# Four graph layers: mask and maximum of the second layer fused per head, and its work put in another order

**Profile.** One profiled execution on the slowest core, in us unless ns is written; L12 is line 12 of the kernel. 1 busy time (PEld: TensorE's weight loads), 2 busy tenths in 40 slices (PEclk: granted clock), 3 DMA queues, 4 the chain that ended last, 5 costly groups with the idle time before them and its releaser, 6 DMA issues.

```text
span 816.9 us, 18855 instructions
## 1 busy us (share of the span) xinstructions
PE 719.8 (88%) x6545; PEld 641.3 (79%) x6545; DVE 671.3 (82%) x1309; ACT 529.0 (65%) x870; POOL 505.1 (62%) x480
## 2 busy tenths in 40 slices
PE   5999999999689999999999999998788788767997
PEld 4888888888478888888888888887766677656997
DVE  4667667666768999999999999999399999968884
ACT  2745554554267777777777777787477778754662
POOL 1632323232278888889988888888255555546983
PEclk9999999999779999999999999999899999999999
DMA  7440000000000000000000000000000000001333
GB/s 223 154 148 32 0 0 0 0 0 0 2 1 2 1 0 0 0 0 0 0 0 0 0 0 0 0 0 0 1 1 0 0 0 0 0 1 53 123 108 128
DMA packets 20915, 19.97 MB, mean 24 GB/s; under 512 B 1696, under 2 KB 20768, under 8 KB 20896
## 3 DMA queue, kind: packets, MB, share of 16 engines
q1 hardware_dynamic: 20896, 19.73, 7.3%
HBM read 11.34 MB, written 8.39 MB: 24 GB/s over the span
## 4 chain that ended last, share of the span: by engine, by line
PE 47%; issue 22%; DVE 16%; ACT 6%; POOL 6%; DMA 2%; SPq 1%; DVEq 0%; POOLq 0%; ACTq 0%
PE ps L241 14%; PE ps L333 12%; PE ps L373 6%; PE ps L362 5%; DVE h_lo L691 4%; PE ps L465 3%; PE ps L523 3%; POOL rstd L1105 2%; DVE xs L791 2%; PE ps L386 2%; DVE st L567 2%; ACT h_t L880 2%; ACT h_hi L884 2%; PE ps L256 2%; DMA xs<-in_x_dram 2%
## 5 line engine op out<-in xcount | busy, mean ns | idle before, releaser
L1149 POOL TENSOR_TENSOR pr<-wstage,mx 128x1024 f32<-128x1024 f32 x64 | 120.9, 1900 | 42.6 <-DVE mx L686 42.6
L1156 POOL TENSOR_TENSOR pr<-pr,rinv 128x1024 f32<-128x1024 f32 x64 | 120.1, 1899 | 7.2 <-DVE rinv L702 7.2
L874 ACT ACTIVATE xn<-xs,nmr,rstd 128x256 f32 (+1 forms) x192 | 99.2, 590 | 7.0 <-POOL nmr L1108 7.0
L678 DVE TENSOR_TENSOR wstage<-ps,maskb 128x1024 f32<-128x1024 f32 x64 | 76.2, 1212 | 23.2 <-PE ps L362 23.2
L567 DVE BATCH_NORM_STATS2 st<-xs 128x6 f32 (+1 forms) x256 | 89.4, 411 | 4.8 <-DMA xs<-in_x_dram 4.1
L1100 POOL TENSOR_TENSOR veps<-mv,eps_c 128x4 f32<-128x4 f32 x64 | 25.6, 400 | 105.8 <-DVE mv L574 105.8
L927 ACT ACTIVATE pr<-pr 128x1024 f32<-128x1024 f32 x64 | 67.7, 1060 | 20.6 <-POOL pr L1149 20.5
L922 ACT ACTIVATE pr_t<-ps 128x512 f32<-128x512 f32 x128 | 69.5, 597 | 16.4 <-PE ps L373 16.4
L686 DVE TENSOR_REDUCE mx<-wstage 128x8 f32<-128x1024 f32 x64 | 76.2, 1211 | 0.6
L695 DVE TENSOR_REDUCE sums<-pr 128x8 f32<-128x1024 f32 x64 | 75.1, 1194 | 0.0
L373 PE MATMUL ps<-ident,pr 128*128 128x128 f32 x512 | 69.9, 280 | 3.5 <-POOL pr L1156 1.9
(11 more groups left out here) (154 smaller groups left out, 2048.0 us busy)
## 6 DMA issues: line engine op xcount, KB each, us to landing
xs<-in_x_dram SPq DMA_DIRECT2D x16, 512.0 KB, 3.4
out_dram<-xs SPq DMA_DIRECT2D x15, 512.0 KB, 3.0
out_dram<-xs SPq DMA_DIRECT2D x2, 256.0 KB, 2.2
wq<-in_L_gnn_Wq_dram SPq DMA_DIRECT2D x1, 256.0 KB, 3.6
wk<-in_L_gnn_Wk_dram SPq DMA_DIRECT2D x1, 256.0 KB, 3.9
wv<-in_L_gnn_Wv_dram SPq DMA_DIRECT2D x1, 256.0 KB, 3.9
w_o<-in_L_gnn_Wo_dram SPq DMA_DIRECT2D x1, 256.0 KB, 5.5
wstage<-in_L_gnn_Wq_dram SPq DMA_DIRECT2D x1, 256.0 KB, 5.7
```

Source lines behind the costliest of these rows:

```text
L678: dve.tensor_tensor(sc[:, b2], ps[:, 0:R, b2 * C * N:(b2 + 1) * C * N].rearrange("p r (f n) -> p r f n", f=C), maskb[:].unsqueeze(1).unsqu ...
L874: i = act.activation(xn[:, b, :], xg(g, b, 1), ACT.Identity, bias=nmr[:, 0, b:b + 1], scale=rstd[:, 0, b:b + 1])
L1149: pool.tensor_tensor(pr[:, half, b2].rearrange("p r f n -> p (r f) n"), sc[:, b2].rearrange("p r f n -> p (r f) n"), bcol(mx[:, b2, :], N) ...
L1156: pool.tensor_tensor(t, t, bcol(rinv[:, 2 * half + b2, :], N), ALU.mult).then_inc(S("prob_ready"), 1)
```

**Timings so far.**

| what | value |
| --- | --- |
| time, median of 3 | 817.18 us (817.05 to 818.64) |
| profiled execution, its own time and its span | 818.7 us, span 816.9 us |
| busy over the span | PE 719.8, DVE 671.3, ACT 529.0, POOL 505.1 us |
| busy in 400 to 460 us (second layer) | PE 56.47, DVE 55.45, ACT 46.67, POOL 51.45 of 60 us |
| one round of the second layer (h_lo on the chain starts at 451.71 and 473.62) | 21.91 us |
| masking, 128x1024 from PSUM, L678, x64 | mean 1212 ns |
| maximum, 128x1024, L686, x64 | mean 1211 ns |
| statistics, 128x256 (most forms), L567 | mean 411 ns |

**Reference program.**

```python
h = jnp.maximum(_layernorm(x, axis=-1), 0.0)
q = (h @ Wq + bq).reshape(b, n, H, HD)      # k, v alike
scores = jnp.einsum('bqhd,bkhd->bhqk', q, k) / jnp.sqrt(jnp.float32(HD))
scores = scores + (1.0 - adj)[None, None, :, :] * -1000000000.0
attn = jax.nn.softmax(scores, axis=-1)
out = jnp.einsum('bhqk,bkhd->bqhd', attn, v).reshape(b, n, d)
x = x + out @ Wo + bo
```

**Modification.** Per graph and half, the masking and the maximum over 1024 elements become eight fused instructions of 128 elements, one a head, that add the mask, write the scores and write the head's maximum; both graphs' maskings stand together, and GpSimd waits for them by graph. On TensorE q's second half is projected first and q's first half last, the turning of a group's first probabilities is moved to the end of the round before, and the output projection of two graphs is split in two calls of one graph, set between other products. On VectorE, ScalarE and GpSimd the sums, exponentials, evictions and scalings are put in another order.

```diff
@@ -36,6 +36,7 @@
     TINY = 1e-30
+    LEAST = -3e38
     assert N == P and GN == 512 and C == 2 and R == 4
@@ -340,11 +341,14 @@
                 pe.wait_ge(lo_ready, g + G + 1)
+                project_f(0, 1, q1_hi, q1_lo, "q_done")
                 if isinstance(g, int) and g == 0:
+                    project_f(0, 0, q1_hi, q1_lo, "q_done")
                     pe.wait_ge(S("fin0"), G)
                     project_f(2, f, k1_hi, k1_lo, "k_done")
-                    project_f(0, f, q1_hi, q1_lo, "q_done")
+                if not (isinstance(g, int) and g == 0):
+                    project_f(0, 0, q1_hi, q1_lo, "q_done")
@@ -387,14 +391,14 @@
-            def project_o(p):
+            def project_o(p, b2, last):
                     pe.wait_ge(S("fin1"), p)
-                for b2 in range(PB):
-                    m = proj_n(half_bank(7, b2), (o_hi, o_lo), nodes(b2), o1_hi, o1_lo)
-                m.then_inc(S("y_done"), 1)
+                m = proj_n(half_bank(7, b2), (o_hi, o_lo), nodes(b2), o1_hi, o1_lo)
+                if last:
+                    m.then_inc(S("y_done"), 1)
@@ -411,21 +415,24 @@
                 project_qk(g)
-                pe.wait_ge(S("v1_ready"), g)
-                turn_p(0, 2 * g - 2, 0)
+                turn_p(0, 2 * g - 2, 1)
                 scores(g, 0)
-                turn_p(0, 2 * g - 2, 1)
                 if first_o:
-                    project_o(2 * g - 3)
+                    project_o(2 * g - 3, 1, False)
                 apply_p(0, 2 * g - 2)
                 turn_p(1, 2 * g - 1, 0)
+                if first_o:
+                    project_o(2 * g - 3, 0, True)
                 turn_next(g)
                 turn_p(1, 2 * g - 1, 1)
+                project_o(2 * g - 2, 1, False)
                 scores(g, 1)
                 v1(g)
-                project_o(2 * g - 2)
                 apply_p(1, 2 * g - 1)
+                project_o(2 * g - 2, 0, True)
+                pe.wait_ge(S("v1_ready"), g + 1)
+                turn_p(0, 2 * g, 0)
@@ -433,6 +440,8 @@
             v1(0)
+            pe.wait_ge(S("v1_ready"), 1)
+            turn_p(0, 0, 0)
             l1(1, False)
@@ -491,17 +500,19 @@
             project2(0, (2, 3, 0, 1)).then_inc(S("h_done"), 1)
-            pe.wait_ge(S("v1_ready"), G)
-            turn_p(0, NP - 2, 0)
             turn_p(0, NP - 2, 1)
-            project_o(NP - 3)
+            for b2 in range(PB):
+                project_o(NP - 3, b2, b2 == 1)
             apply_p(0, NP - 2)
+            pe.wait_ge(S("pt_ready"), 8 * G - 4)
             turn_p(1, NP - 1, 0)
             turn_p(1, NP - 1, 1)
-            project_o(NP - 2)
+            for b2 in range(PB):
+                project_o(NP - 2, b2, b2 == 1)
             apply_p(1, NP - 1)
             spread_s2(0)
-            project_o(NP - 1)
+            for b2 in range(PB):
+                project_o(NP - 1, b2, b2 == 1)
             turn(2 * G + 1, 5)
@@ -672,19 +683,16 @@
                 p = 2 * g + half
-                dve.wait_ge(S("s_done"), p + 1)
                 if not (isinstance(g, int) and p < 1):
                     dve.wait_ge(S("shifted"), 2 * p + b2 - 1)
-                dve.tensor_tensor(sc[:, b2], ps[:, 0:R, b2 * C * N:(b2 + 1) * C * N].rearrange(
-                    "p r (f n) -> p r f n", f=C),
-                    maskb[:].unsqueeze(1).unsqueeze(1).broadcast_to([P, R, C, N]), ALU.add)\
-                   .then_inc(S("masked"), 1)
-
-            def max_scores(g, half, b2):
-
-                dve.wait_ge(S("masked"), 4 * g + 2 * half + b2 + 1)
-                dve.tensor_reduce(mx[:, b2, :], sc[:, b2].rearrange("p r f n -> p (r f) n"), AX_X,
-                                  ALU.max).then_inc(S("max_ready"), 1)
+                dve.wait_ge(S("s_done"), p + 1)
+                dve.nop(nofuse=True)
+                for r in range(R):
+                    for f in range(C):
+                        o = b2 * C * N + f * N
+                        i = dve.tensor_tensor_reduce(sc[:, b2, r, f, :], ps[:, r, o:o + N], maskb[:], 1.0, LEAST, ALU.add,
+                                                     ALU.max, mx[:, b2, r * C + f:r * C + f + 1])
+                i.then_inc(S("masked"), 1)
@@ -717,28 +725,24 @@
                 mask_scores(g, 0, 1)
-                max_scores(g, 0, 0)
-                max_scores(g, 0, 1)
+                if has_y:
+                    add1(g - 2, 1, 2 * g - 3)
                 if has_o:
                     o_lo_part(2 * g - 2)
-                if has_y:
-                    add1(g - 2, 1, 2 * g - 3)
+                sum_probs(2 * g, 0, 0)
+                invert_sums(2 * g, 0, 0)
                 mask_scores(g, 1, 0)
-                max_scores(g, 1, 0)
                 mask_scores(g, 1, 1)
                 lo_1(g + G + 1)
-                max_scores(g, 1, 1)
-                sum_probs(2 * g, 0, 0)
-                invert_sums(2 * g, 0, 0)
                 sum_probs(2 * g, 0, 1)
-                if has_o:
-                    add1(g - 1, 0, 2 * g - 2)
                 invert_sums(2 * g, 0, 1)
                 sum_probs(2 * g + 1, 1, 0)
-                sum_probs(2 * g + 1, 1, 1)
                 if has_o:
                 invert_sums(2 * g + 1, 1, 0)
+                if has_o:
+                    add1(g - 1, 0, 2 * g - 2)
+                sum_probs(2 * g + 1, 1, 1)
                 invert_sums(2 * g + 1, 1, 1)
@@ -950,32 +954,37 @@
+                take_q(g, 1)
+                if first:
+                    take_q(g, 0)
+                else:
+                    exponent(2 * g - 1, 1, 1)
                 take_k(g, 0)
-                take_q(g, 0)
                 take_k(g, 1)
-                take_q(g, 1)
                 if first:
                 else:
-                    for j in range(PB * C):
-                        take_turned(2 * g - 2, j)
+                    take_q(g, 0)
+                    take_turned(2 * g - 2, 2)
+                    take_turned(2 * g - 2, 3)
                     o_hi_part(2 * g - 2)
-                    for j in range(C):
-                        take_turned(2 * g - 1, j)
+                    take_turned(2 * g - 1, 0)
+                    take_turned(2 * g - 1, 1)
+                exponent(2 * g, 0, 0)
                 h_part(g + G + 1, 0)
                 if not first:
-                    for j in range(C, PB * C):
-                        take_turned(2 * g - 1, j)
-                exponent(2 * g, 0, 0)
+                    take_turned(2 * g - 1, 2)
+                    take_turned(2 * g - 1, 3)
+                normalise(g + G + 2, nxt)
                 exponent(2 * g, 0, 1)
                 hi_part(g + G + 1)
-                normalise(g + G + 2, nxt)
                 take_v(g)
                     o_hi_part(2 * g - 1)
-                exponent(2 * g + 1, 1, 1)
+                take_turned(2 * g, 0)
+                take_turned(2 * g, 1)
@@ -1043,12 +1052,11 @@
+            exponent(NP - 1, 1, 1)
             spread_in(0)
-            take_turned(NP - 2, 0)
-            take_turned(NP - 2, 1)
-            take_h(0, 1)
             take_turned(NP - 2, 2)
             take_turned(NP - 2, 3)
+            take_h(0, 1)
             o_hi_part(NP - 2)
@@ -1143,7 +1151,7 @@
                 p = 2 * g + half
-                pool.wait_ge(S("max_ready"), 2 * p + b2 + 1)
+                pool.wait_ge(S("masked"), 2 * p + b2 + 1)
                 if not (isinstance(g, int) and p < 2):
@@ -1159,13 +1167,14 @@
                     shift_scores(g, 0, b2)
+                scale_probs(2 * g, 0, 0)
                 pool.wait_ge(S("fin0"), g + 1)
                     shift_scores(g, 1, b2)
-                for half in range(2):
-                    for b2 in range(PB):
-                        scale_probs(2 * g + half, half, b2)
+                scale_probs(2 * g, 0, 1)
+                for b2 in range(PB):
+                    scale_probs(2 * g + 1, 1, b2)
```

**Forecast.** TensorE was taken to set the second layer's pace, VectorE nearly as full; after the change, a chain through VectorE's fused sets made rounds of 23.1 us, 1.2 longer, 18 us over 15 rounds: 817 becomes 835 us, range 803 to 854.

**After the run.** New time over old: 1.0866, so slower.

| | before | after |
| --- | --- | --- |
| time, median | 817.48 us | 888.90 us |
| span of the profiled execution | 816.9 us | 886.2 us (own time 889.44) |
| busy: PE, DVE, ACT, POOL | 719.8, 671.3, 529.0, 505.1 us | 745.7, 649.5, 523.9, 520.0 us |
| mean granted clock | 0.977 | 0.960 |
| one round of the second layer | 21.91 us | 27.27 us |

The ratio is 1.0866, with an interval of 1.0849 to 1.0883: the kernel became 71 us slower. VectorE has less to do than before, 649.5 us against 671.3, and still the round grew by 5.36 us.

What follows compares the result with a forecast made beforehand.

Steps and rivals of the forecast that it cites:

- the reason given: Second layer: a round becomes a chain through VectorE's fused sets, 23.1 us, 1.2 us longer.
- the prediction's chain: Second-layer round: projections 5.84 us, a turning 0.87, scores 1.17, then fused sets and further pieces, 23.1 us in all.
- The price of a fused instruction: VectorE's masking with maximum: about 0.22 us for 128 elements plus 0.07 us to write the maximum, eight make 2.31 us.
- The chain through both pairs of sets: VectorE, second layer: two sets of 4.62 us in all before turn_next, two more of 4.62 us before h_lo.
- VectorE's h_lo: VectorE's writing of h_lo, behind the second pair of fused sets, counted as 2.09 us of the round's chain.
- The halved output projection: On TensorE, a filler of the new order that does not help while VectorE's sets end last; half takes 0.70 us.
- The rival that the prediction named: Fused instruction itself writes the maximum: set 1.75 us, VectorE off the chain, round about 21.1 us, 805 us; faster 0.36.

**Why the prediction was wrong.**

The prediction said slower, 835 us (803 to 854); the kernel took 888.9. That it was slower was forecast, but the reason given did not come about, so the direction is luck.

**The main cause** is a semaphore count on ScalarE. The change makes TensorE project q's second half first and its first half last, but the eviction of the second half still waits until two q projections of the round are done. So ScalarE stands idle for 4.57 of the 5.86 us in which the four projections are made, and then runs four evictions and an exponential while TensorE, after one turning, waits: 2.58 us idle in each of 15 rounds. Behind 13 of these waits the granted clock averages 0.72 over 6.20 us (0.50, or 1.2 GHz, in the middle of them), which makes the products there 1.60 us longer. With this count alone put right the kernel took 828.4 us, 61 us less, of the 71 that it had lost. The step that failed: the prediction's chain went from the projections over a turning of 0.87 us straight to the scores, so it put the wait for ScalarE's evictions at nothing, without comparing the counts of the waits with the new order of the products. It measured 2.58 us a round, and 1.60 more by the clock.

**The price of a fused instruction** was the term that carried its sum: 0.22 us for 128 elements and 0.07 more for a second instruction that writes the maximum out, 2.31 us for a set of eight. The second instruction exists (83 ns), but it runs beside the next fused one; from start to start it is 0.21 us, 1.7 us a set. The part for the elements was right, and adding the short one was wrong. The page of the Trainium skill that the prediction named ("VectorE: DVE Perf Modes", section "Two Vector instructions with no wait between them") is borne out on there being two instructions. It does not follow that their times add, and the measurement decides.

**The chain through both pairs of sets** was to make a round of 23.1 us: two fused sets ahead of the turning of the next group's x, and two more ahead of h_lo. It did not come about. In the changed kernel fused sets are on the chain of waits only in the second round and in the last, and with the fused instructions alone put into the old kernel they are on it in no round; the time was then 826.6 us. That the round with the count put right is 23.09 us is a coincidence with the sum: it is made of other pieces. The first of the two places, ahead of the turning of the next x, does end a wait once the count is right and the output projection is whole again.

**VectorE's h_lo was taken at 2.09 us as if it were fixed.** It was not: the form takes 1.22 us alone, and it grows with the time that it shares with GpSimd's subtraction. The fused instructions hand GpSimd its maxima earlier, so the second subtraction of a pair, which used to come after h_lo, now meets it. h_lo takes 2.79 us with the fused instructions alone; in the changed kernel both subtractions of a pair meet it, and it takes 2.46. With GpSimd's last subtraction held until h_lo was written, the kernel with the fused instructions alone took 805.6 us instead of 826.6, and 13 us less than the kernel before. These 13 us are not shown to be a gain of the fused instructions: the kernel before loses up to 12 us to the same meeting (its 16 h_lo take 31.4 us, and 16 of 1.22 us are 19.6), and it was not run with that wait. The Trainium skill, "SBUF — State Buffer", section "Who interferes with whom", states that a VectorE instruction with two inputs from SBUF contends with a GpSimd instruction that reads SBUF; by that rule, the trace agrees, here by up to 1.57 us on 1.22.

**The halved output projection** was called a filler that does not help. It does harm: its second half, now later, is what ScalarE waits for before it writes the next o_hi (the high part of the attention's output), and the eviction h_t, for which the second scores wait, stands behind o_hi in ScalarE's list. With the count put right and this projection whole again the kernel took 814.6 us, 14 us less than with the count alone, and 0.55% under the kernel before.

**The rival that the prediction named** was that the maximum costs no second instruction, that VectorE then leaves the chain, and that the kernel takes 805 us. It had the price of a set nearly right (1.75 against 1.7 us), though not its reason, and missed both waits on ScalarE.

**The sum.** By the ratios, 61 us for the late wait, 14 us for the split projection, and a gain of 4.5 us for all the rest together make the 71. The trace gives the same total: from the first q eviction of the layer to the last it is 409.9 us against 332.7, 77.2 longer (15 rounds longer by 5.36 would be 80, but two have no low clock). Outside of them 7.9 us come back. The first q eviction comes at 210.2 us instead of 214.7, now that both q projections of the first group are ahead of the wait for the layer before; and from the last one to the end of the span it is 266.1 us instead of 269.5. That leaves 69.3 us, the growth of the span. The gain of the rest is of this kind too: with both faults mended a round is 22.1 us, still not under the 21.9 of the kernel before. So the cheaper fused instructions and the rest of the new order, with an h_lo that takes 0.4 us more, made no round shorter.

**What to carry to other kernels.**

A wait on a counting semaphore stands for a place in the producer's order, not for one result. Whoever changes the order of products has to go through every count that waits on them; the sign in a profile is an engine that idles until the last of several like instructions and then works them off in a bunch. Each wait in an in-order list also delays all that stands behind it, so look past the instruction that waits to what the other engines need next. And an instruction's duration is not a constant when another engine reads the same memory (h_lo took from 1.22 to 2.79 us here): when work gets faster, ask what will now run beside it.

**What the runs showed of the hardware.**

- A fused masking and maximum of 128 elements from PSUM costs VectorE 0.21 us from start to start, with its read-out of 83 ns hidden: 1.7 us for 1024 elements in eight pieces, where the two whole instructions took 2.42.
- In the changed kernel each of 15 idle times of 2.58 us on TensorE came at a granted clock of 1.00. Behind 13 of them the clock averaged 0.72 over 6.20 us, behind the other two it stayed 1.00. In the old kernel with nothing but the late wait the 15 idle times were of 1.6 us, and over the 6.20 us behind each the clock was 1.00.
- h_lo (two operands from SBUF) took 1.22, 1.64, 2.09 and 2.79 us with 0, 0.56, 1.00 and 1.69 us shared with a GpSimd subtraction that had begun before it: it lost nearly all of the shared time, but for 0.12 to 0.14 us. Those subtractions kept their 1.90 us. In the changed kernel the second of a pair begins after h_lo has begun (448.24 against 446.85 us) and takes 2.87 us: there GpSimd loses, 0.97 of the 1.11 us that they share.
